# Two PSUM banks per maximum in an attention loop, with the banks shared out four and two

### Which function is being tuned?

```python
def _L0_attn_ref(x, Wq, bq, Aq, Bq, Wk, bk, Ak, Bk, Wv, bv, Av, Bv, Wo, bo, Ao, Bo):
    def _lora_linear(x, W, b, A, B):
        return x @ W.T + b + SCALE_LORA * (x @ A.T @ B.T)
    Q = _lora_linear(x, Wq, bq, Aq, Bq).reshape(N, S, HEADS, HEAD_DIM)
    K = _lora_linear(x, Wk, bk, Ak, Bk).reshape(N, S, HEADS, HEAD_DIM)
    V = _lora_linear(x, Wv, bv, Av, Bv).reshape(N, S, HEADS, HEAD_DIM)
    energy = jnp.einsum('nqhd,nkhd->nhqk', Q, K) / jnp.sqrt(jnp.float32(HEAD_DIM))
    attn = jax.nn.softmax(energy, axis=-1)
    out = jnp.einsum('nhqk,nkhd->nqhd', attn, V).reshape(N, S, EMBED)
    return _lora_linear(out, Wo, bo, Ao, Bo)
...
x = L0_attn_x
xn = _layernorm(x, axis=-1)
x = x + _L0_attn_ref(xn, ...) + _L0_ffn_ref(xn, ...)
xn = _layernorm(x, axis=-1)
x = x + _L1_attn_ref(xn, ...) + _L1_ffn_ref(xn, ...)
```

### Which lines change?

One VectorE instruction takes the maxima of two neighbouring banks (two heads) where it took those of one. The six banks that the two score tiles share are divided into four for maxima and two for scores; they were three and three. A matmul for maxima waits for the pair of banks before the last to be read, one for scores for the exponential two before it. The sum of the projected output into X, which stood between the third and the fourth maximum of unit 5, now stands between the two pairs.

```diff
--- before.py
+++ after.py
@@ -849,10 +849,10 @@
     OF = sb("c_OF", [P, S])
     UNITS = GRP * TPB
     AHEAD = 2 * TPB
-    SCB, OB, MB = 3, 6, 7
+    SCB, OB, MB = 4, 6, 7
     HEAD = (2, 3, 0, 1)
 
-    TURNS = 3
+    M_TURNS, S_TURNS = 4, 2
     MAXIMA_TURNED = (0, 5, 8, 12)
     GROUP_TURNED = (2, 6, 10, 14)
     M_DMAS = 2
@@ -912,9 +912,9 @@
 
                 r, t = u // TPB, u % TPB
                 k = QUAD * (UNITS * n + u) + j
-                wait(pe, mx_read, k - TURNS + 1)
+                wait(pe, mx_read, k // 2 - 1)
                 strip = slice(STRIP * (j // PAIR), STRIP * (j // PAIR) + PARTS)
-                nc.tensor.matmul(PS[:, k % TURNS, :], Q2[strip, par, r, j % PAIR, t * P:(t + 1) * P], K2[strip, par, r, :],
+                nc.tensor.matmul(PS[:, k % M_TURNS, :], Q2[strip, par, r, j % PAIR, t * P:(t + 1) * P], K2[strip, par, r, :],
                                  start=True, stop=True).then_inc(mx_made, 1)
 
             def turn_maxima(n, r):
@@ -930,9 +930,9 @@
             def scores(n, par, u, i):
                 r, t = u // TPB, u % TPB
                 k = QUAD * (UNITS * n + u) + i
-                wait(pe, exp_done, k - TURNS + 1)
+                wait(pe, exp_done, k - S_TURNS + 1)
                 strip = slice(STRIP * (HEAD[i] // PAIR), STRIP * (HEAD[i] // PAIR + 1))
-                nc.tensor.matmul(PS[:, SCB + k % TURNS, :], K2[strip, par, r, t * P:(t + 1) * P],
+                nc.tensor.matmul(PS[:, SCB + k % S_TURNS, :], K2[strip, par, r, t * P:(t + 1) * P],
                                  Q2[strip, par, r, HEAD[i] % PAIR, :], start=True, stop=True).then_inc(s_made, 1)
 
             def results(n, par, u, half):
@@ -1047,7 +1047,7 @@
                         act.wait_ge(s_made, k + 1)
                         if j == 0:
                             wait(act, pv_done, UNITS * n + u - 1)
-                        nc.scalar.activation(PR[:, u % 2, HEAD[j], :], PS[:, SCB + k % TURNS, :], ACT.Exp).then_inc(exp_done, 1)
+                        nc.scalar.activation(PR[:, u % 2, HEAD[j], :], PS[:, SCB + k % S_TURNS, :], ACT.Exp).then_inc(exp_done, 1)
                     if t == 0 and r > 0:
                         copy_group(n, r - 1)
                     if t == 0 and r == 0 and not first:
@@ -1061,16 +1061,16 @@
 
         @block.vector
         def _(dve):
-            def maximum(n, par, u, j):
+            def maxima(n, par, u, j):
                 r, t = u // TPB, u % TPB
                 k = QUAD * (UNITS * n + u) + j
-                dve.wait_ge(mx_made, k + 1)
-                nc.vector.tensor_reduce(MX[:, r % 2, j, t:t + 1], PS[:, k % TURNS, :], AX.X, ALU.max,
+                dve.wait_ge(mx_made, k + 2)
+                nc.vector.tensor_reduce(MX[:, r % 2, j:j + 2, t], PS[:, k % M_TURNS:k % M_TURNS + 2, :], AX.X, ALU.max,
                                         negate=True).then_inc(mx_read, 1)
 
             def split_maxima(n, r):
 
-                dve.wait_ge(mx_read, QUAD * (UNITS * n + TPB * (r + 1)))
+                dve.wait_ge(mx_read, QUAD // 2 * (UNITS * n + TPB * (r + 1)))
                 wait(dve, m_turned, GRP * n + r - 1)
                 nc.vector.tensor_copy(MHL[:, r % 2, 0, :, :], MX[:, r % 2, :, :]).then_inc(mx_high, 1)
                 dve.wait_ge(mx_high, GRP * n + r + 1)
@@ -1103,13 +1103,11 @@
                     more = not (last and u + AHEAD >= UNITS)
                     mx = ahead(n, par, u)
                     if more:
-                        maximum(*mx, 0)
-                        maximum(*mx, 1)
-                        maximum(*mx, 2)
+                        maxima(*mx, 0)
                     if u == 5 and not first:
                         add_output(n - 1)
                     if more:
-                        maximum(*mx, 3)
+                        maxima(*mx, 2)
                     if u == MAXIMA_TURNED[r] and not (last and r == GRP - 1):
                         copy_maxima(n if r < GRP - 1 else n + 1, (r + 1) % GRP)
                     if u == GROUP_TURNED[r] and r > 0:
@@ -1121,8 +1119,8 @@
                             split_maxima(mx[0], mx[2] // TPB)
 
             for u in range(AHEAD):
-                for j in range(QUAD):
-                    maximum(0, 0, u, j)
+                for j in range(0, QUAD, 2):
+                    maxima(0, 0, u, j)
                 if u == TPB:
                     copy_maxima(0, 0)
                 if u % TPB == TPB - 1:
```

### Where does the old version spend its time?

The page is one execution under the profiler, slowest core; times in us unless marked ns, Lnnn a source line. Parts: engine busy times, 40 slices in busy tenths (PEclk is TensorE's granted clock), DMA queues, the critical chain, the costliest instruction groups (busy, mean ns, idle before and its releaser), DMA issues. The chain is left out here.

```text
span 917.2 us, 15382 instructions
## 1 busy us (share of the span) xinstructions
PE 757.1 (83%) x5426; PEld 406.6 (44%) x5426; DVE 663.0 (72%) x1459; ACT 491.1 (54%) x970; POOL 171.6 (19%) x187
## 2 busy tenths in 40 slices
PE   2767299989898998989898979999177879877995
PEld 1645112322323232323223247777156667656774
DVE  6266699979898897979798214444359888888875
ACT  1334018858687776868687733333045455445552
POOL 5046375000000000000000000000444442344100
PEclk9779659989999898989899979999678899889997
DMA  6742312010101010000100001111000000000000
GB/s 154 200 147 93 97 52 87 6 45 3 49 3 49 2 49 3 27 23 4 48 1 3 1 24 55 50 55 42 20 13 12 24 13 18 18 24 11 13 13 23
DMA packets 51327, 36.03 MB, mean 39 GB/s; under 512 B 6798, under 2 KB 49142, under 8 KB 51254
## 3 DMA queue, kind: packets, MB, share of 16 engines
q1 hardware_dynamic: 48080, 30.07, 11.4%
q0 software_dynamic: 2304, 4.46, 1.8%
q10 hardware_dynamic: 870, 0.54, 0.2%
HBM read 18.80 MB, written 13.63 MB: 35 GB/s over the span
## 5 line engine op out<-in xcount | busy, mean ns | idle before, releaser
L1068 DVE TENSOR_REDUCE c_MX<-PS 128x1 f32<-128x512 f32 x512 | 321.5, 679 | 46.7 <-PE PS L917 45.2
L1050 ACT ACTIVATE PR<-PS 128x512 f32<-128x512 f32 x512 | 283.0, 600 | 130.7 <-PE PS L935 127.3
L917 PE MATMUL PS<-K,ARENA 48*128 48x512 bf16 x512 | 194.1, 416 | 16.0 <-PEq L598 7.2
L935 PE MATMUL PS<-ARENA,K 64*128 64x512 bf16 x512 | 185.1, 403 | 0.0
L948 PE MATMUL PS<-PR,VB 128*32 128x256 f32 x2048 | 171.1, 407 | 1.0 <-ACT c_OS L1040 0.5
L1237 POOL DMA_INDIRECT WALL<-results_sorted,d_slots x32 | 37.0, 1157 | 503.7 <-DVE d_slots L1522 495.3
L917 PEld LDWEIGHTS PS<-K,ARENA 48*128 48x128 bf16 x512 | 45.2, 95 | 168.7 <-DVE c_MX L1068 123.3
L827 DVE TENSOR_TENSOR b_HX<-PS,b_SG 128x352 f32<-128x352 f32 x40 | 21.0, 524 | 63.2 <-ACT b_SG L797 63.2
L948 PEld LDWEIGHTS PS<-PR,VB 128*32 128x32 f32 x2048 | 41.6, 110 | 50.7 <-issue 33.7
L749 PE MATMUL PS<-WALL,b_XBT 128*128 x160 | 57.1, 481 | 0.0
L935 PEld LDWEIGHTS PS<-ARENA,K 64*128 64x128 bf16 x512 | 44.6, 94 | 13.1 <-ACT PR L1050 5.8
(11 more groups left out here) (251 smaller groups left out, 1217.1 us busy)
## 6 DMA issues: line engine op xcount, KB each, us to landing
qk_parts<-TURNS SPq DMA_DIRECT2D x8, 512.0 KB, 2.9
ARENA<-qk_parts SPq DMA_DIRECT2D x96, 32.0 KB
K<-qk_parts SPq DMA_DIRECT2D x48, 64.0 KB
tokens_sorted<-zeros SPq DMA_DIRECT2D x1, 2560.0 KB, 10.9
b_XB<-tokens_sorted SPq DMA_DIRECT2D x40, 64.0 KB, 1.9
results_sorted<-b_YB SPq DMA_DIRECT2D x40, 64.0 KB, 1.5
VB<-V SPq DMA_DIRECT2D x8, 288.0 KB
X<-in_L_attn_x SPq DMA_DIRECT2D x8, 256.0 KB, 6.3
```

Source lines behind the costliest of these rows:

```text
L917: nc.tensor.matmul(PS[:, k % TURNS, :], Q2[strip, par, r, j % PAIR, t * P:(t + 1) * P], K2[strip, par, r, :], start=True, stop=True).then_ ...
L935: nc.tensor.matmul(PS[:, SCB + k % TURNS, :], K2[strip, par, r, t * P:(t + 1) * P], Q2[strip, par, r, HEAD[i] % PAIR, :], start=True, stop ...
L1050: nc.scalar.activation(PR[:, u % 2, HEAD[j], :], PS[:, SCB + k % TURNS, :], ACT.Exp).then_inc(exp_done, 1)
L1068: nc.vector.tensor_reduce(MX[:, r % 2, j, t:t + 1], PS[:, k % TURNS, :], AX.X, ALU.max, negate=True).then_inc(mx_read, 1)
```

### How long did it take before?

| what | value |
|---|---|
| median of 3 runs | 930.02 us (921.29 to 935.6) |
| the profiled execution's own time | 918.97 us |
| its span | 917.2 us |
| TensorE matmuls busy | 757.1 us (83%) |
| VectorE busy | 663.0 us (72%), of it the 512 maxima (L1068) 321.5 us |
| ScalarE busy | 491.1 us (54%), of it the 512 exponentials (L1050) 283.0 us |
| VectorE idle before maxima | 46.7 us |
| ScalarE idle before exponentials | 130.7 us |
| TensorE weight loads idle before L917 | 168.7 us, 123.3 of it until a maximum |

### What did the forecast say?

Plain units, bound by VectorE's maxima before, would be bound by the two-bank score ring through ScalarE. Terms +16, +6, -3.5 and -1.5 came to +17 us, giving 947 us, range 924 to 968.

### Did it help?

Slower: a run takes 4.3% more time than it did.

The changed kernel takes 967.76 us (median of 4 runs, 958.97 to 980.67) against 927.27 us for the kernel before on the same chip: a ratio of 1.0427, with a 95% interval of 1.0308 to 1.0547. It is 4% slower.

What follows compares the result with a forecast made beforehand.

Steps and rivals of the forecast that it cites:

- a clock lowered by more waiting: Outside the sum: more idle TensorE could lower the granted clock elsewhere, the reason given for the range going up.
- The ring of two score banks: Attention, plain units: the third score matmul waits for the next unit's first exponential, ending at 2.84 us; 2.9 us a unit.
- Units with the transposes of results: Attention units with transposes between the matmuls: they last longer and are bound by TensorE; no loss counted.
- The size: Whole kernel: the summed effect of all terms, +17 us.
- the loss of a plain unit: Attention: about nine plain units in each of 8 batches, 2.69 us before, lose 0.22 us each, +16 us.
- the forecast's two terms for the ring: Attention: plain units, 72 x 0.22 = +16 us, and the copy of results once per four units, 32 x 0.2 = +6.
- A maximum over two banks: VectorE in attention: one instruction over two banks reads the same elements, estimated 1.15 us against 2 x 0.61.
- The opening 32 maxima: VectorE's opening maxima: the change saves 1.5 us there.
- That pairing costs nothing: Attention: with four banks, maxima stop holding TensorE back; no loss was counted for pairing.
- The shorter stall: Sum into X, one maximum earlier: the 2.23 us stall in each of seven batches shrinks by about 0.5, -3.5 us.
- the way to the other side: After the sum's stall: clock stays up, seven batches regain 20 us; with a shorter ring 918 us. Faster by over 2%: 0.09.

### Why was the prediction right about slower, and too small?

The main cause of the loss is the third score bank that was taken away. With nothing else altered, two score banks instead of three brought the kernel from 929.48 us to 954.21 and 968.45 us in its two quicker runs and 983.01 and 997.65 in the others (ratio 1.0371, 1.0256 to 1.0486). At full clock they alone lengthen a group of four units from 11.02 to 12.31 us; the changed kernel has 12.32.

The forecast was 947 us in a range of 924 to 968; measured were 967.76, 0.24 us inside its end. Of the forecast's three outcomes slower by over 2% had a chance of 0.46, and staying within 2% had 0.45. That the number fell into the range is luck: the range went up for a clock lowered by more waiting, while at full clock the batches alone explain 8 x 5.1 = 41 us.

- **The ring of two score banks (from a bank's matmul through its exponential to the next matmul into that bank), forecast at 2.9 us a unit: right.** A third score matmul has to wait until TensorE's remaining work of the unit (1.79 us), the way to the next exponential (0.46) and that exponential (0.59) are through. Measured: 2.89. With exponentials over 256 columns (387 ns instead of 597) the same unit took 2.68, shorter by just that difference. Units with the transposes of results lost nothing (3.46 and 3.47 us), also as reckoned.
- **The size, forecast at +17 us, measured at +40: the term that failed is the loss of a plain unit, taken as 0.22 us because the kernel before was given 2.69 us for all nine plain units of a batch.** The 2.69 was read at one place, in the slowest kind. The unit behind one that transposes results had run in 2.21 us, and no matmul of it is shown waiting; a likely reason, argued and not tried, is that VectorE and ScalarE catch up during the transposes. The three kinds lost 0.68, 0.25 and 0.36 us with two score banks, three units of each in a batch: 3.9 us, where the forecast's two terms for the ring come to 2.8. The count of nine was right, but the ring also takes 0.67 us in the unit with the projection (3.50 to 4.17), which the forecast left out. In all, two score banks alone make a full-clock batch 4.5 us longer (48.56 to 53.04), 36 us in eight, against a forecast of 22.
- **A maximum over two banks, estimated at 1.15 us against 2 x 0.61: about right, and worth less than thought.** One pair alone takes 1.22 us and one single 0.69. Back to back, singles start 0.60 us apart (597 ns) and pairs at the closest 1.13 us (1131 ns), so a pair saves some 0.06 us. The Trainium skill, page "Vector Engine (DVE) Microarchitecture Reference", section "Measured stream behaviour on trn2", gives about 75 ns per instruction beside a cost per column; this case's trace comes near it, with 2 x 597 - 1131 = 63 ns. The opening 32 maxima, forecast to save 1.5 us, took 19.4 us instead of 19.8 from the first start to the last end. Elsewhere VectorE no longer set the pace.
- **That pairing costs nothing: missed.** With single maxima on the same four and two banks a full-clock batch is 52.45 us, with pairs 53.65. A pair starts when its second bank is written and ends 1.23 us later, and the work that VectorE does behind it, the scaled results and the copy of the maxima, reaches TensorE's transposes late: their units take 4.19 instead of 3.65 us and 4.14 instead of 3.60, and TensorE is recorded waiting there for those two tiles, up to 0.7 us each time. That is 1.2 us a batch, about 10 us in eight. The kernel with single maxima took 951.41 us (ratio 1.0259 against 1.0427).
- **The shorter stall, TensorE's wait for the sum into X, forecast at -3.5 us: right in size, and the clock behind it was the larger part.** Moved alone, the sum into X made the kernel faster, 912.05 against 929.48 us (ratio 0.9838, 0.9778 to 0.9897): the stall shrank from 2.23 to 1.63 us, 4 us in all, and the granted clock stayed at 1.00 where it had stood at 0.59, worth another 12.5 us. The prediction named a clock that stays up as the way to the other side, worth 20 us. Little of it came in the changed kernel: six full-clock batches would be 30.5 us longer, and the trace shows 25.0 (303.95 to 328.98 us), as stretches at half clock cost 7.0 us in them where they had cost 12.5.
- **What is left beyond that is the clock, and it isn't settled.** In the second trace of the changed kernel (953.73 us) attention, from the first exponential to the last copy, took 437.3 us against 402.6 before, +34.7: +6.6 up to the first sum, +25.1 in six batches, +3.0 behind. In the first trace (980.67 us) the same stretch took 454.3: the clock stood at half through the last batch, and its part took 55.7 us instead of 38.6. Runs of the changed kernel lie between 953.73 and 980.67 us, on the whole those with a higher mean granted clock faster. The Trainium skill, page "TensorE: Matmul & The Clock Gate", Part 1, says that the default state is throttled and that activity releases the throttle. The traces agree in that from the first of the seven sums to the last each fall came right behind TensorE's waits around a sum, within 3 us of the sum's start. The length of those waits alone doesn't decide it. With the kernel before (2.23 us) the clock fell behind six of seven, with the sum moved alone (1.63) behind none. With two score banks alone (0.45 and then 1.39) it fell behind six, with single maxima on four and two banks (0.45 and 0.80) behind three, and in each trace of the changed kernel (0.45 and 0.95) behind four. Once it then stood at 0.56 for 16 us in which matmuls were busy for 15.05 us. What starts and ends such a stretch was not tried.

### What carries over to other kernels?

When banks are moved from one ring to another, reckon the period of the ring that loses: issue distance to the write that waits, plus pipeline time, plus the consumer, and compare it with the real length of every kind of unit, not with the one unit that was slowest before. An engine that is busy half of the time can set the pace as soon as its producer may run only two buffers ahead and issues in order behind other work. Widening a consumer's instruction saved only some 0.06 us a pair here, and delayed everything that stood behind it on that engine; and where changes come in a bundle, the one that helps may be the smallest edit (here a sum moved by one instruction, worth 17 us).

### What was not expected of the hardware?

Moving one VectorE instruction, 0.6 us less of a stall, kept TensorE's clock at its full 2.4 GHz behind all seven sums, where it had dropped to 1.2 GHz behind six: over the six batches between them 12.5 of the 16.5 us gained. Yet the changed kernel, with still shorter waits at that place, lost the full clock behind four of seven. And a kernel slowed by a short ring spread more from run to run than the kernel before (953.73 to 980.67 us against 918.1 to 935.6); its two traces differ in the places and lengths of their stretches at half clock.
